# Router logits of four batches gathered in one bank, and a gather on GpSimd ahead of expert 0's

**Profile.** How to read it: one execution, slowest core, us unless ns; L and a number is a source line. 1 busy time by engine, 2 the same in 40 slices (tenths; PEclk the granted TensorE clock), 3 DMA queues, 4 the chain that set the end, 5 groups by cost and what they waited for, 6 DMA issues and landing times.

```text
span 1488.9 us, 18852 instructions
## 1 busy us (share of the span) xinstructions
PE 1460.1 (98%) x6604; PEld 1198.9 (81%) x6604; DVE 966.6 (65%) x1662; ACT 730.0 (49%) x999; POOL 393.5 (26%) x363
## 2 busy tenths in 40 slices
PE   9994999999999999999999999999999999999998
PEld 8773788888888888888888888888888888888887
DVE  6666677677647775677647774677556864777543
ACT  7773454464445444454445443554445443554442
POOL 1000200406410471117320661137210751030003
PEclk9996899999999999999999999999999999999999
DMA  7864665755244642526262641544252724451113
GB/s 261 225 181 113 171 232 179 172 153 99 51 94 106 128 63 71 127 68 111 42 146 68 134 58 58 141 90 89 55 136 66 130 48 106 107 114 57 50 43 57
DMA packets 168237, 163.79 MB, mean 110 GB/s; under 512 B 111472, under 2 KB 111696, under 8 KB 167120
## 3 DMA queue, kind: packets, MB, share of 16 engines
q1 hardware_dynamic: 147120, 120.18, 32.4%
q0 software_dynamic: 20880, 42.40, 13.9%
q10 hardware_dynamic: 144, 0.01, 0.0%
HBM read 113.13 MB, written 33.75 MB: 99 GB/s over the span
## 4 chain that ended last, share of the span: by engine, by line
PE 97%; DVE 1%; DMA 1%; issue 0%; ACT 0%; POOL 0%; SPq 0%; DVEq 0%; ACTq 0%; POOLq 0%
PE Pt L1839 20%; PE BBt L1839 20%; PE Pt L1779 18%; PE BBt L1779 18%; PE BBt L1768 6%; PE Pt L1723 5%; PE BBt L1548 5%; PE Pt L1585 1%; PE BBt L1564 1%; PE BBt L1850 1%; PE Pt L1613 0%; PE Pt L1737 0%; PE BBt L1752 0%; DMA XR<-y_rows,idx 0%; DMA XB<-in_x0T 0%
## 5 line engine op out<-in xcount | busy, mean ns | idle before, releaser
L1839 PE MATMUL Pt<-RG 128*128 128x512 f32 x1176 | 283.5, 389 | 0.0
L1839 PE MATMUL BBt<-RG 128*128 128x512 f32 x1170 | 281.7, 389 | 0.0
L1779 PE MATMUL BBt<-XT,RG 128*128 128x512 f32 x1176 | 280.2, 389 | 0.0
L1779 PE MATMUL Pt<-XT,RG 128*128 128x512 f32 x1176 | 279.2, 389 | 0.0
L1779 PEld LDWEIGHTS Pt<-XT,RG 128*128 128x128 f32 x1176 | 220.7, 188 | 46.0 <-DVE PU L1347 0.3
L1839 PEld LDWEIGHTS Pt<-RG 128*128 128x128 f32 x1176 | 220.4, 188 | 46.3 <-issue 0.5
L1779 PEld LDWEIGHTS BBt<-XT,RG 128*128 128x128 f32 x1176 | 220.5, 188 | 46.1
L1839 PEld LDWEIGHTS BBt<-RG 128*128 128x128 f32 x1170 | 219.2, 188 | 47.5 <-issue 2.3
L593 POOL DMA_INDIRECT slots<-VS,slot x192 | 206.0, 1073 | 58.5 <-issue 58.5
L1368 DVE TENSOR_TENSOR RG<-RAW,RG 128x512 fp32r<-128x512 f32 x98 | 68.0, 694 | 163.7 <-ACT RG L861 163.7
L861 ACT ACTIVATE RG<-RAW 128x512 fp32r<-128x512 f32 x98 | 61.8, 631 | 228.4 <-PE BBt L1839 228.4
(11 more groups left out here) (273 smaller groups left out, 1777.8 us busy)
## 6 DMA issues: line engine op xcount, KB each, us to landing
RAW<-in_W SPq DMA_DIRECT2D x224, 256.0 KB, 3.1
W1R<-in_W SPq DMA_DIRECT2D x32, 256.0 KB, 3.5
W2R<-in_W SPq DMA_DIRECT2D x32, 256.0 KB, 3.7
y_rows<-XR SPq DMA_DIRECT2D x32, 256.0 KB, 2.6
XB<-in_xT SPq DMA_DIRECT2D x7, 1024.0 KB, 6.5
slots<-VS,slot POOLq DMA_INDIRECT x192
B<-in_b SPq DMA_DIRECT2D x8, 256.0 KB, 7.6
WTraw<-in_WT SPq DMA_DIRECT2D x4, 256.0 KB, 5.0
```

Of the source, the lines that this page charges most:

```text
L1779: last = mm((Pt, BBt)[g % 2][:, bank, :], wslot(g)[:, a, w, 128 * k:128 * k + 128], XT[:, b, d, k, :], start=(begins and k == 0 and m == 0 ...
L1839: last = mm((Pt, BBt)[t // 4][:, t % 4, :], hslot(j)[:, a, hcol(t):hcol(t) + 128], wk(jj)[:, d, :], start=(j == 0 and m == 0), stop=(j == ...
```

**Timings so far.**

- time, median of 3 runs: 1492.34 us (1490.67 to 1495.67)
- the profiled execution's own time, its span: 1490.7 us, 1488.9 us
- TensorE matmul busy: 1460.1 us, 98% of the span
- VectorE, ScalarE, GpSimd busy: 65%, 49%, 26% of the span
- chain that ended last: TensorE 97%, VectorE 1%, DMA 1%
- turns of the logits (line 1613): 7 times 8 matmuls
- batch 1's first matmul in the chain (line 1548): 22.06 us
- expert 0's first rows: DMA in the chain, then ScalarE takes them: 149.71 us for 4.47 us, 154.20 us
- granted TensorE clock, 152.2 to 153.4 us and 155.0 to 157.1 us: 1.00 and 0.50

**Reference program.**

```python
styles = w @ (affine_w * gain).T + affine_b              # 8 batches x 512 channels
y = einsum('blc,oc->blo', x * styles, weight) * dcoefs   # 8 x 512 x 512
y = clip(y + bias, -256, 256)
xt = y.reshape(4096, 512)
scores = softmax(xt @ Wr, axis=-1)                       # 8 experts
G, idx = top_k(scores.T, 1024)                           # for each expert
X_in = xt[idx]
h = gelu(einsum('ekd,edh->ekh', X_in, W1) + b1)          # 8 experts, 2048 wide
X_e = einsum('ekh,ehd->ekd', h, W2) + b2
out = zeros.at[idx].add(G * X_e)
return x + out
```

**Change tried.** Router: the stationary operand is now a 128-column block, zeros but for the 16 router columns, cut out of a wider strip of zeros (`RWZ`) so that batch b's logits land in rows 32 (b mod 4) to 32 (b mod 4) + 15 of one bank; the matmuls of four batches accumulate in that bank (three in the second group). Copying out, turning and normalizing happen once for batches 0 to 3 and once for 4 to 6. The strip is cleared by GpSimd and filled by ScalarE at the start. GpSimd also issues one more indirect gather of 128 rows, whose data nobody reads, once the first quarter of expert 0's one-hot is built; the fourth real gather, into the same buffer, waits for it.

```diff
@@ gpsimd, start @@
+            eng.memset(asf(RWZ[:, :, :]), 0.0).then_inc(s_rz, 1)
             eng.memset(PS[:, :], 0.0).then_inc(s_p, 1)
...
@@ gpsimd, before expert 0's gathers @@
             for i in range(4):
                 eng.wait_ge(s_yd[i], 16 * 8)
+
+            eng.wait_ge(s_oh, 1)
+            eng.indirect_dma_start(XR[:, 3, :], None, y_d[:, :],
+                                   bass.IndirectOffsetOnAxis(VS[:, 0, 0, 0:1].bitcast(u32), 0)).then_inc(s_rdy, 16)
             eng.wait_ge(s_idx, 1)
             for c in range(8):
+                if c == 3:
+                    eng.wait_ge(s_rdy, 16)
                 gather(c, 0, c)
@@ scalar @@
-            def l1(b):
-                eng.wait_ge(s_rp, b + 1)
-                if b:
-                    eng.wait_ge(s_lt, b)
-                eng.activation(L1[:, :], (TB, IB)[b % 2][0:2 * E, :], ACT.Copy).then_inc(s_l1, 1)
+            def l1(g):
+                eng.wait_ge(s_rp, (4, 7)[g])
+                if g:
+                    eng.wait_ge(s_lt, 1)
+                eng.activation(L1[:, :], (TB, IB)[g], ACT.Copy).then_inc(s_l1, 1)
...
             eng.activation(RW[:, :, 0:E], wr[:, :, :], ACT.Copy).then_inc(s_wr, 1)
+            eng.wait_ge(s_wr, 2)
+            eng.wait_ge(s_rz, 1)
+            eng.activation(RWZ[:, :, 112:112 + 2 * E], asf(RW[:, :, :]), ACT.Copy).then_inc(s_wr, 1)
             eng.wait_ge(s_id, 1)
             eng.activation(IR[:, :], ident[:, :], ACT.Copy).then_inc(s_idr, 1)
             eng.wait_ge(s_dvv, 1)
             eng.activation(dsq[:, :, :], dv[:, :, :], ACT.Sqrt).then_inc(s_dsq, 1)
...
-                if b:
-                    l1(b - 1)
+                if b in (4, 7):
+                    l1(b // 5)
...
+                if b in (4, 7):
+                    exps(b // 5)
                 if b:
-                    exps(b - 1)
                     evac(b, 3)
@@ vector @@
-            def softmax(q):
-                eng.wait_ge(s_lt, q + 1)
-                lt = AB[q % 2][:, 0:4 * E].rearrange("p (t e) -> p t e", t=4)
+            def softmax(g):
+                nb = (4, 3)[g]
+                n = 4 * nb
+                eng.wait_ge(s_lt, g + 1)
+                lt = AB[g][:, 0:128].rearrange("p (t b e) -> p b t e", t=4, b=4)[:, 0:nb]
...
+                if b in (4, 7):
+                    softmax(b // 5)
                 if b:
-                    softmax(b - 1)
                     clip(b, 3)
@@ tensor @@
             def router(b):
...
-                        last = mm((TB, IB)[b % 2][0:2 * E, :], RW[:, c, :], Y[:, c, :],
-                                  start=(c == 0 and n == 0), stop=(c == 3 and n == 1))
+                        last = mm((TB, IB)[b // 4], RWZ[:, c, lo:lo + 128], Y[:, c, :],
+                                  start=(b % 4 == 0 and c == 0 and n == 0), stop=(b in (3, 6) and c == 3 and n == 1))
...
                 for t in range(4):
-                    last = mm(AB[b % 2][:, E * t:E * t + E], L1[:, 128 * t:128 * t + 128], PS[:, :],
+                    last = mm(AB[g][:, 32 * t:32 * t + 32], L1[:, 128 * t:128 * t + 128], PS[:, :],
                               start=True, stop=True)
...
                 cond(b, 2, (0, 1, 2, 3))
-                router_t(b - 1)
+                if b in (4, 7):
+                    router_t(b // 5)
                 cond(b, 3, (0, 1, 2, 3))
```

More of the change, by code:

```diff
@@ L82, in adaln_moe_kernel @@
         WHL = at("WHL", 56, [128, 2, 4, 512], f32r)
+        RWZ = at("RWZ", 72, [128, 4, 240], f32r)
         YT = [at("YT0", 128, [128, 4, 512], f32), at("YT1", 136, [128, 4, 512], f32)]
@@ L109, in adaln_moe_kernel @@
         RW = sb("RW", [128, 4, 2 * E], f32r)
-        L1 = sb("L1", [2 * E, 512], f32)
-        PS = sb("PS", [2 * E, E], f32)
+        L1 = sb("L1", [128, 512], f32)
+        PS = sb("PS", [128, 4 * E], f32)
         BOS = sb("BOS", [128, 128], bf16)
@@ L121, in adaln_moe_kernel @@
         gtab = sb("gtab", [128, 2], f32)
[L122 to L126, removed]
+        mx = sb("mx", [128, 16], f32)
+        lg = sb("lg", [128, 16, E], f32)
+        ex = sb("ex", [128, 16, E], f32)
+        sm = sb("sm", [128, 16], f32)
+        rs = sb("rs", [128, 16], f32)
         SC = OB[:, :, :].rearrange("p c n -> p (c n)")
@@ L324, in adaln_moe_kernel @@
         s_rp = sem("s_rp")
+        s_rz = sem("s_rz")
         s_l1 = sem("s_l1")
@@ L402, in adaln_moe_kernel @@
         s_tr = sem("s_tr")
+        s_rdy = sem("s_rdy")
         s_xl = sem("s_xl")
@@ L541, in _ @@
             eng.affine_select(out=PS[:, :], in_=PS[:, :], compare_op=ALU.not_equal, fill=1.0,
-                              base=0, pattern=[[-1, E]], channel_multiplier=1).then_inc(s_p, 1)
+                              base=0, pattern=[[-32, 4], [-1, E]], channel_multiplier=1).then_inc(s_p, 1)
             eng.wait_ge(s_p, 3)
             eng.affine_select(out=PS[:, :], in_=PS[:, :], compare_op=ALU.not_equal, fill=1.0,
-                              base=-E, pattern=[[-1, E]], channel_multiplier=1).then_inc(s_cst, 1)
+                              base=-E, pattern=[[-32, 4], [-1, E]], channel_multiplier=1).then_inc(s_cst, 1)
             eng.memset(KCB[:, :], -float(K) / 16.0).then_inc(s_p, 1)
@@ L564, in _ @@
             eng.iota(VS[:, :, :, 0], pattern=[[128, NT], [0, E]], base=0, channel_multiplier=1)
-            eng.wait_ge(s_S, NB)
+            eng.wait_ge(s_S, 3)
             for t in range(4):
@@ L687, in upper, with exps @@
                 eng.activation(planes(b, 0, c), words(b, c)[:, :, :, 1], ACT.Copy).then_inc(s_pu, 1)
-            def l1(b):
-                eng.wait_ge(s_rp, b + 1)
-                if b:
-                    eng.wait_ge(s_lt, b)
-                eng.activation(L1[:, :], (TB, IB)[b % 2][0:2 * E, :], ACT.Copy).then_inc(s_l1, 1)
-            def exps(b):
-                eng.wait_ge(s_lg, b + 1)
-                eng.activation(ex[:, :, :], lg[:, :, :], ACT.Exp).then_inc(s_ex, 1)
+            def l1(g):
[3 more added lines that the diff above has]
+                eng.activation(L1[:, :], (TB, IB)[g], ACT.Copy).then_inc(s_l1, 1)
+            def exps(g):
+                n = (16, 12, 4)[g]
+                eng.wait_ge(s_lg, g + 1)
+                eng.activation(ex[:, 0:n, :], lg[:, 0:n, :], ACT.Exp).then_inc(s_ex, 1)
             eng.dma_start(cin[:, :], condT).then_inc(s_c["cond"], 16)
@@ L741, in _ @@
             upper(NB - 1, 3)
-            exps(NB - 1)
+            exps(2)
             for c in range(4):
@@ L1044, in lower @@
                 eng.tensor_copy(planes(b, 1, c), words(b, c)[:, :, :, 0]).then_inc(s_pl, 1)
-            def softmax(q):
-                eng.wait_ge(s_lt, q + 1)
-                lt = AB[q % 2][:, 0:4 * E].rearrange("p (t e) -> p t e", t=4)
[L1049 to L1058, removed]
+            def softmax(g):
[3 more added lines that the diff above has]
+                lt = AB[g][:, 0:128].rearrange("p (t b e) -> p b t e", t=4, b=4)[:, 0:nb]
+                m3 = mx[:, 0:n].rearrange("p (b t) -> p b t", b=nb)
+                link(eng.tensor_reduce(m3, lt, AX.X, ALU.max))
+                if g:
+                    eng.wait_ge(s_ex, g)
+                eng.tensor_tensor(lg[:, 0:n, :].rearrange("p (b t) e -> p b t e", b=nb), lt,
+                                  m3[:, :, :, None].broadcast_to([128, nb, 4, E]), ALU.subtract).then_inc(s_lg, 1)
+                eng.wait_ge(s_ex, g + 1)
+                link(eng.tensor_reduce(sm[:, 0:n], ex[:, 0:n, :], AX.X, ALU.add))
+                link(eng.reciprocal(rs[:, 0:n], sm[:, 0:n]))
+                eng.tensor_tensor(S[:, 16 * g:16 * g + n, :], ex[:, 0:n, :],
+                                  rs[:, 0:n, None].broadcast_to([128, n, E]), ALU.mult).then_inc(s_S, 1)
             for b in range(NB):
@@ L1082, in _ @@
             eng.tensor_copy(C0[:, :], TT[:, 0, :])
-            eng.wait_ge(s_S, NB - 1)
+            eng.wait_ge(s_S, 2)
             eng.tensor_copy(S0[:, 0:NT - 4], S[:, 0:NT - 4, 0])
-            eng.wait_ge(s_ex, NB - 1)
-            eng.wait_ge(s_lt, NB)
-            link(eng.tensor_reduce(lg[:, :, :], Pt[:, :, 16:16 + 2 * E].rearrange("p t (h e) -> p t e h", h=2), AX.X,
+            eng.wait_ge(s_ex, 2)
+            eng.wait_ge(s_lt, 3)
+            link(eng.tensor_reduce(lg[:, 0:4, :], Pt[:, :, 16:16 + 2 * E].rearrange("p t (h e) -> p t e h", h=2), AX.X,
                                    ALU.add))
-            link(eng.tensor_reduce(mx[:, :], lg[:, :, :], AX.X, ALU.max))
-            eng.tensor_tensor(lg[:, :, :], lg[:, :, :], mx[:, :, None].broadcast_to([128, 4, E]),
+            link(eng.tensor_reduce(mx[:, 0:4], lg[:, 0:4, :], AX.X, ALU.max))
+            eng.tensor_tensor(lg[:, 0:4, :], lg[:, 0:4, :], mx[:, 0:4, None].broadcast_to([128, 4, E]),
                               ALU.subtract).then_inc(s_lg, 1)
[L1092 to L1097, removed]
+            eng.wait_ge(s_ex, 3)
+            link(eng.tensor_reduce(sm[:, 0:4], ex[:, 0:4, :], AX.X, ALU.add))
```

(25 more changed lines are left out.)

**Estimate beforehand.** TensorE was taken as the bound, 97% of the chain of waits being its own work. Terms -5.3 (turns), -1.2 (gather), +0.9 (stall) and +0.4 (given back) summed to -5.2 us: 1487.1 us, range 1483.5 to 1490.3.

**After the run.** The kernel needs nearly the same time, 0.39% less.

| | before | after |
|---|---|---|
| time, median of 9 runs | 1492.34 us (1490.65 to 1495.69) | 1486.87 us (1484.84 to 1489.40) |
| ratio | | 0.9961, 95% interval 0.9951 to 0.9971 |
| span of the profiled execution | 1488.9 us | 1487.3 us |
| instructions | 18852 | 18726 |

The account below looks back on a forecast made before the run.

Parts of the forecast that it names:

- Five turns give 5.3 us: TensorE's stream, logits: five of seven turns removed, 0.98 us each plus about 0.08 us for the switch, 5.3 us gained.
- The zeros are free: Router matmuls: same number and 512 columns; a 128-column stationary costs 0.230 us a matmul in `cond`, against the router's 0.231.
- The two turns left, the wider normalizations and the tighter input split give back 0.4 us: First stage: remaining turns, two wider normalizations and the tighter split of the next batch's input may lose 0.4 us.
- The extra gather saves 1.2 us: GpSimd before expert 0: the extra gather pays the first-gather price during the one-hots; expert 0 starts some 1.2 us earlier.
- if that is the price of a first gather after a long idle: Condition on the gather gain: first starts 0.84 us after its wait, takes 1.41; second follows after 0.30, takes 0.96.
- Filling the strip of zeros with the router's columns stalls TensorE by 0.9 us: Start, ScalarE: fill waits for VectorE, table load behind it; batch 0's first copy out ends late, TensorE stalls 0.9 us.
- The clock may fall to half in the first stage: Strongest way to slower: a stall halves TensorE's granted clock for some ten microseconds, ending near 1494 us; chance of slower 0.05.

**Why the prediction was right, and which of its terms were mis-sized.**

The main cause of the gain is TensorE's own time in the five turns of the logits that are gone. TensorE is busy for 98% of the span and the chain of waits is its stream, so what it no longer does comes off the end. A batch with a turn took 13.97 us before and one without takes 13.04 us: 4.65 us for five. With five turns of the old form put back as dummies that nobody reads, and all else left grouped, the batches took 13.97 us again and the kernel 1492.97 us, the time before within 0.13%. (In that kernel's profiled execution 4.66 us came back by the batches, and another 1.26 us by the last batch's logits, over which the granted clock fell to half.) The fewer copies, exponentials and softmax steps on ScalarE and VectorE bought nothing by themselves.

Point by point:

- *Five turns give 5.3 us.* The first stage gained 5.2 us, 4.65 us by the five that are gone and 0.54 us by the two that are left. The prediction counted 1.06 us for a turn and its switch, and that was right: the 48 matmuls of a batch take 11.05 us beside a turn, so a batch without one would take 12.91 us, 1.06 us less than before. It takes 13.04 us, since TensorE now waits for the next batch's input (third point). The two turns left became shorter by 0.27 us each, which was not foreseen. The dummies tell why: with a 16-row stationary operand a batch took 13.97 us, with a 128-row one 13.67 us; the first load of the 16-row form starts only with its matmul, after 0.35 us of idle loading, the 128-row one 0.22 us ahead of it, under the matmuls that go before. The Trainium skill, page "TensorEngine Tiling (Array Packing)", section Key Properties, says that changing the tiling mode drains TensorE. The 0.3 us of a turn at the step from 128 rows to 16 would fit that, but no row here tells the tiling mode, and the step from 128 stationary columns to 16, in the router before, shows no such pause.
- *The zeros are free.* Right: the router matmuls follow each other at 0.23 us with 16 stationary columns and with 128.
- *The two turns left, the wider normalizations and the tighter input split give back 0.4 us.* The size came out at 0.5 us, but by other parts. The turns gave nothing back, they gained 0.54 us. The split of the next batch's input cost most: in each of the five batches without a turn TensorE's weight loads stop 0.39 us for it, and 48 matmuls take 11.16 to 11.19 us instead of 11.05 us, 0.65 us in all. The three-batch normalization held TensorE 0.17 us ahead of the last batch's logits, and those logits took 0.24 us more behind that stop, at a granted clock of 1.00 to their end in both kernels, much as batch 1's first matmuls took 0.22 us more behind their stop at the start.
- *The extra gather saves 1.2 us.* The step that failed is "if that is the price of a first gather after a long idle": only half of it is. A second gather starts 0.54 us sooner and runs 0.45 us shorter than a first, 0.99 us together, so that 1.2 us was too much from the start. The first real gather now starts 0.27 us after the list of tokens instead of 0.84 us, but takes 1.24 us although another ran just before it; without the extra one it takes 1.42 us, later ones 0.95 us. So most of the long duration stays. VectorE's 1.28 us of weight splitting runs beside that gather, for 0.38 us of it before and 1.01 us after; whether it holds the gather up was not tried. From the list to expert 0's third group of matmuls the change gained 0.64 us, and taking the extra gather out alone cost 0.6 to 1.0 us.
- *Filling the strip of zeros with the router's columns stalls TensorE by 0.9 us.* The mechanism was right, the size depends on how TensorE starts. The load of the table for ScalarE's square root did move behind VectorE's rest of the router, from 15.89 to 22.25 us. The Trainium skill, page "ScalarE: Activation LUTs", section "Step-by-step: what each stage is for", says that where the table a function needs is not the active one, the compiler places the load right before that function; the traces agree, 1.28 us right behind the copies and ahead of the root. In the profiled execution of the kernel after, where TensorE itself came 3.8 us late, the stall cost 0.26 us (0.04 us of waiting and 0.22 us lost in the matmuls behind it); in two executions of kernels with the same start where TensorE was quick, 0.77 us (0.55 and 0.22 us) and 0.49 us (0.27 and 0.22 us). With the fill moved behind the root the table load ran ahead again and the 0.22 us were back; the kernel's time, 1486.24 against 1486.87 us, does not show the difference.
- *The clock may fall to half in the first stage.* It did not: it was 1.00 from 27 to 119 us in both. The 1494 us named for that case are too long for ten microseconds at half speed, which cost about 5 us (an estimate; with the 16-row dummies 2.8 us at half speed cost the logits 1.26 us) and end near 1492 us.

That the sum of -5.2 us met the measured outcome (the chain of waits became 5.46 us shorter, its first 22 us left out) is in part luck: the terms of the gather and of the stall were each too large by about 0.6 us and erred in opposite directions, and what the input split took was made up by the two turns left.

**What to carry to other kernels.**

Where TensorE's stream is the chain, count what a small step costs from the same stretch with and without it, and not from its own rows alone: the switch in front of it and the refilling behind it belong to it, and depend on the shape of its stationary operand. Then ask what TensorE meets sooner once the step is gone: here the next batch's input, which was in time before and then cost 0.13 us a batch. An operation with a wait, put into an in-order engine ahead of a table load, moves the load behind the wait; put it behind the function that needs the table. A profile of one execution can differ by more than the change (here 3.9 us at the start): cut the chain at marks that both kernels have before reading a difference of the spans.

**What the runs showed of the hardware that was not expected.**

- A 16-row stationary operand between 128-row ones costs TensorE's ability to load ahead: 0.35 us without a load in each of the seven turns before and of the five dummy turns, and none with a 128-row operand, whose four matmuls take no longer (0.81 against 0.98 us in the chain). A 128-row operand with 16 columns, as the router had before, has no such gap: its matmuls followed at 0.23 us.
- The granted clock fell to half while the last batch's 16-column matmuls still ran, in one execution each of the two kernels with dummy turns: 0.72 from 123 to 125 us and 0.52 from 121 to 123 us, for 1.3 and 1.4 us. In the other four kernels it fell as these matmuls ended or up to 1.5 us behind. What sets the moment was not tried.
- TensorE's first 12 large matmuls took 3.0 us or 4.6 to 5.2 us, from one execution to the next, though the granted clock is given as 1.00 there, but for one of the slow ones (0.72 from 7.5 to 13.5 us).
